# A transformer block: loops of pairs written out as one program over three stack buffers

## What was changed

All loops are written out: one list of steps for the whole run, from which each engine takes its own. Projections are made two pairs ahead, over the batches' borders too, into one of three stack buffers. The value products of four query tiles go into one bank, where the product with [high | ones | low] values is split in two that add up in the same columns, so that VectorE evacuates them with one reciprocal and one multiplication. Work banks are two for maxima and transposes and two for the long products. The next batch's x is normalised and quantised beside the w2 and value products of the batch before it, not in the pairs.

```diff
--- before.py
+++ after.py
...
-PAIR_ORDER = """
-    proj x now proj now proj now proj now st st proj now st now proj st now st proj pv now st
-    proj now st pv st proj now st proj proj now x proj x pv proj st proj st proj next proj pv st
-    next st next st next pv st next next st st pv st xt xt next pv next next xt pv next ot ot ot
-    ot next
-""".split()
-LAST_ORDER = """
-    x now now x now now now x st now st now st now st now st pv st st now st now pv st xt xt xt
-    pv st st st pv st st pv st st pv st st ot ot pv pv ot ot
-""".split()
-def pair_steps(with_next, with_x):
...
+def proj_tail(g, n):
+    return [("pe", g, n), ("ph", g, n), ("stk", g, n)]
+def phase(g):
+    b, p = divmod(g, PAIRS)
+    out = []
+    for s in range(2 * NU):
+        h, u = divmod(s, NU)
+        if s == 0 and p > 0:
+            out += [("lo", g - 1, 1, NU - 1), ("mneg", g, 1)]
+        if s == 0 and 1 <= p <= 6 and g + 3 < G:
+            out.append(("wl", g + 3))
+        if s == 0 and p == 6:
+            out.append(("wo0", b))
+        if p == 5 and b + 1 < B and s in (8, 16):
+            out.append(("xsl", b + 1, s // 16))
+        if s == NU:
+            out.append(("mneg", g + 1, 0))
+        if s == 1 and p > 0:
+            out.append(("mt", g, 1))
+        if s == NU + 1 and g + 1 < G:
+            out.append(("mt", g + 1, 0))
+        if g + 1 < G:
+            out.append(("max", g + 1, h, u))
+        out.append(("st", g, h, u))
+        if s > 0:
+            out.append(("lo", g, (s - 1) // NU, (s - 1) % NU))
+        if s == 1 and p > 0:
+            out.append(("ml", g, 1))
+        if s == NU + 1 and g + 1 < G:
+            out.append(("ml", g + 1, 0))
+        if g + 2 < G:
+            if s % 4 == 0 and s > 0:
+                out += proj_tail(g + 2, s // 4 - 1)
+            if s < 16:
+                out.append(("proj", g + 2, s // 4, s % 4))
+        if s == 1 and p > 0:
+            out.append(("pv", g - 1, 1, 1))
+        if s == 3 and p > 0:
+            out += [("pvo", g - 1, 1, 1), ("ot", g - 1, 1)]
+        if s == 4:
+            if p > 0:
+                out.append(("otl", g - 1, 1))
+            out.append(("pv", g, 0, 0))
+        if s == 6:
+            out.append(("pvo", g, 0, 0))
+        if s == 10:
+            out.append(("pv", g, 0, 1))
+        if s == 12:
+            out.append(("pvo", g, 0, 1))
+        if s == 13:
+            out.append(("pv", g, 1, 0))
+        if s == 15:
+            out += [("pvo", g, 1, 0), ("ot", g, 0)]
+        if s == 16:
+            out.append(("otl", g, 0))
+    return [x for x in out if x[0] != "mneg" or x[1] < G]
+def values(b):
+    out = []
+    for i in range(2 * NT):
+        c, t = divmod(i, NT)
+        if i == NT:
+            out.append(("ones", b))
+        out.append(("v", b, t, c))
+        if b + 1 < B:
+            k = (b + 1) * NT + i // 2
+            if i % 2 == 0:
+                out += [("xf", k), ("xsw", k)]
+                if i // 2 + 2 < NT:
+                    out.append(("xl", k + 2))
+                if i >= 2:
+                    out += [("xb", k - 1), ("xqw", k - 1)]
+                if i // 2 + 1 < NT:
+                    out.append(("xs", k + 1))
+            else:
+                if i // 2 + 1 < NT:
+                    out.append(("xq", k + 1))
+                else:
+                    out += [("xb", k), ("xqw", k)]
+        if b == 0 and i % 2 == 1:
+            g, n = divmod(i // 2, 4)
+            out += [("proj", g, n, s) for s in range(SEGS)] + proj_tail(g, n)
+            if n == 3:
+                out.append(("wl", g + 2))
+        if b == 0 and 9 <= i < 15:
+            for j in range(3 * (i - 9), 3 * (i - 9) + 3):
+                out.append(("max", 0, j // NU, j % NU))
+            if i == 11:
+                out.append(("mneg", 0, 0))
+            if i == 12:
+                out += [("mt", 0, 0), ("ml", 0, 0)]
+            if i == 14:
+                out.append(("mneg", 0, 1))
+        if b == 0 and i == 15:
+            out += [("mt", 0, 1), ("ml", 0, 1)]
+    return out
+def ffn(b):
+    out = []
+    for t in range(NT):
+        for c in range(2):
+            out.append(("ffn", b, t, c))
+        if t == 3 and b + 1 < B:
+            k = (b + 1) * NT
+            out += [("xl", k), ("xl", k + 1), ("xs", k)]
+        if t == 6 and b + 1 < B:
+            out.append(("xq", (b + 1) * NT))
+    return out + [("wl", PAIRS * b + (2 if b else 0)), ("wl", PAIRS * b + (3 if b else 1))]
+def outputs(b):
+    g = PAIRS * b + PAIRS - 1
+    more = b + 1 < B
+    out = [("lo", g, 1, NU - 1)] + [("mneg", g + 1, 1)] * more
+    out += [("dl", b), ("outp", b, 0, 0), ("pv", g, 1, 1), ("dl2", b)] + [("mt", g + 1, 1), ("ml", g + 1, 1)] * more
+    out += [("outp", b, 0, 1), ("pvo", g, 1, 1), ("ot", g, 1), ("otl", g, 1)]
+    for half in range(2):
+        for t in range(NT):
+            out.append(("out", b, half, t))
+        if more:
+            out.append(("wv", b + 1, half))
+    return out
+def whole():
+    out = ffn(0) + values(0)
+    for b in range(B):
+        for p in range(PAIRS):
+            out += phase(PAIRS * b + p)
+        out += outputs(b)
+        if b + 1 < B:
+            out += ffn(b + 1) + values(b + 1)
+    return out
+PROG = whole()
...
+        slot = [s_r[:, 0:4096], s_r[:, 4096:8192], wo_r[:, 0:4096]]
...
+        WK = [ctx.enter_context(nc.psum_tensor(f"work{i}", [T, CH], fp32)) for i in range(2)]
+        AC = [ctx.enter_context(nc.psum_tensor(f"long{i}", [T, CH], fp32)) for i in range(2)]
...
-            with eng.Fori(0, B - 1) as b:
...
-            with eng.Fori(0, PAIRS // 2 - 1) as j:
...
-                                    pe.matmul(bank[:, o:o + 2 * D + 1], P[:, pu, 0, q:q + T],
-                                              V[:, kb, head, 0:2 * D + 1], start=(kb == 0), stop=False,
-                                              skip_group_check=True)
-                                    ins = pe.matmul(bank[:, o:o + D + 1], P[:, pu, 1, q:q + T],
-                                                    V[:, kb, head, 0:D + 1], start=False, stop=(kb == qt),
-                                                    skip_group_check=True)
-                            ins.then_inc(pv_full, 1)
...
+                    pe.wait_ge(st_free, st_number(g, h, 0) + (NU if half else 3))
+                    for i in range(4):
+                        qt = 4 * half + i
+                        o = i * (D + 1)
+                        for kb in range(qt + 1):
+                            pu, q = block_at(kb, qt)
+                            pe.matmul(PV[:, o:o + D + 1], P[:, pu, 0, q:q + T], V[:, kb, head, 0:D + 1],
+                                      start=(kb == 0), stop=False, skip_group_check=True)
+                            pe.matmul(PV[:, o:o + D], P[:, pu, 0, q:q + T], V[:, kb, head, D + 1:2 * D + 1],
+                                      start=False, stop=False, skip_group_check=True)
+                            ins = pe.matmul(PV[:, o:o + D + 1], P[:, pu, 1, q:q + T], V[:, kb, head, 0:D + 1],
+                                            start=False, stop=(kb == qt), skip_group_check=True)
+                    ins.then_inc(pv_full, 1)
...
-                        elif kind == "pv":
-                            n = a * 4 + c
-                            src = PV[:, 0:2 * (2 * D + 1)].rearrange("p (i w) -> p i w", i=2)
-                            v.wait_ge(o_done, gp * 8 + n + 1)
-                            v.wait_ge(pv_half, gp * 8 + n + 1)
-                            v.reciprocal(pv_rec[:, n % 2, :, :], src[:, :, D:D + 1])
-                            v.tensor_tensor(pv_num[:, n % 2, :, :], src[:, :, 0:D], pv_lo[:, n % 2, :, :],
-                                            ALU.add).then_inc(pv_free, 1)
...
+                elif kind == "pvo":
+                    g, h, half = at
+                    n = pv_number(g, h, half)
+                    v.wait_ge(pv_full, n + 1)
+                    if h == 0 and g >= 1:
+                        v.wait_ge(wrk_full, WRK["ot", g - 1, half] + 1)
+                    me.step(v.reciprocal(pv_rec[:, :, :], PV4[:, :, D:D + 1]))
+                    v.tensor_tensor(ost[:, 4 * half:4 * half + 4, h * D:(h + 1) * D], PV4[:, :, 0:D],
+                                    pv_rec[:, :, :].to_broadcast((T, 4, D)), ALU.mult).then_inc(pv_free, 1)
...
```

More of the change, by code:

```diff
@@ L50 @@
 ]
+NU = len(ST_UNITS)
 PROJ_UNITS = [(1, 0), (0, 0), (0, 1), (1, 1)]
-MAX_NEEDS = {0: [(0, 64), (1, 64)], 2: [(0, 128)], 6: [(1, 128)]}
-NU = len(ST_UNITS)
 SEGS = 4
+W_ORDER = [NT * m + i for m in (2, 1, 0, 3) for i in range(NT)]
+W2_EVERY = 3
+SHIFT = 32768.0
+NEG = -1.0e30
 def block_at(kb, qt):
@@ L112, in first_steps @@
[L112 to L132, removed]
@@ L135, in has_hi @@
[L135 to L165, removed]
@@ new lines @@
+WRK = numbered(x for x in PROG if x[0] in ("max", "mt", "ot"))
+PRO = numbered([("bias",)]
+               + [y for t in range(NT + 1)
```

(173 more changed lines are left out.)

1033 lines of the change are left out of this document (458 added, 575 removed).

## What the kernel has to compute

```python
B, S, H = 4, 1024, 1024            # 16 heads of 64
xn = layernorm(x)                  # x (4, 1024, 1024) float32
q, k, v = split(xn @ W_qkv.T + b_qkv)
scores = where(causal, -inf, q @ k.T / 8)        # per head
attn = softmax(scores) @ v
ffn = dequant(fp8(xn * scale)) @ dequant(fp8(input2 * scale1))   # 1024 x 1024
out = x + (attn @ W_out.T + b_out) + ffn
```

## Where the time went without the edit

| engine | busy us | share | instructions |
| --- | --- | --- | --- |
| PE (TensorE) | 2348.9 | 86% | 15,681 |
| DVE (VectorE) | 1448.8 | 53% | 2,928 |
| ACT (ScalarE) | 1041.9 | 38% | 1,961 |
| POOL (GpSimd) | 666.4 | 24% | 620 |

### Its profile

How to read it: one execution, slowest core, us unless ns; L and a number is a source line. 1 busy time by engine, 2 the same in 40 slices (tenths; PEclk the granted TensorE clock), 3 DMA queues, 4 the chain that set the end, 5 groups by cost and what they waited for, 6 DMA issues and landing times.

```text
span 2740.1 us, 47359 instructions
## 1 busy us (share of the span) xinstructions
PE 2348.9 (86%) x15681; PEld 1263.1 (46%) x15681; DVE 1448.8 (53%) x2928; ACT 1041.9 (38%) x1961; POOL 666.4 (24%) x620
## 2 busy tenths in 40 slices
PE   1155999889889999889979999898979999989979
PEld 1143445545544445445544445454544445555544
DVE  6753237777841127667751227676761225666641
ACT  1142016556630016546640015564650014555540
POOL 5573203323320203322411202232331101111100
PEclk9556999999989999999989999999989999999999
DMA  7358412232263502232263612223244511221122
GB/s 272 135 213 316 171 34 72 64 98 69 61 265 112 191 29 73 69 94 67 59 235 120 220 35 65 66 70 94 58 176 179 213 33 40 53 63 44 42 92 92
DMA packets 139105, 305.14 MB, mean 111 GB/s; under 512 B 17516, under 2 KB 66692, under 8 KB 138884
## 3 DMA queue, kind: packets, MB, share of 16 engines
q1 hardware_dynamic: 136836, 302.06, 32.6%
q10 hardware_dynamic: 2048, 0.27, 0.1%
HBM read 174.08 MB, written 77.59 MB: 92 GB/s over the span
## 4 chain that ended last, share of the span: by engine, by line
PE 61%; issue 10%; ACT 7%; DVE 7%; DMA 7%; POOL 6%; SPq 1%; DVEq 0%; ACTq 0%; POOLq 0%
PE work L605 25%; PE proj L605 21%; ACT scores L868 3%; DMA ffn_part<-stack_region 3%; PE pv L714 3%; PE work L629 3%; PE scores L692 2%; PE scores L694 2%; ACT p_region L867 2%; POOL wo_region L1205 2%; PE pv L717 2%; POOL wo_region L1206 2%; DMA wqk_region<-in_L_ffn_input_dram 1%; DMA stack_region<-qk_stage 1%; DVE wo_region L906 1%
## 5 line engine op out<-in xcount | busy, mean ns | idle before, releaser
L605 PE MATMUL proj<-xs_region,wqk_region 128*128 128x512 f16 x3072 | 740.2, 383 | 26.9 <-issue 25.9
L1135 DVE TENSOR_TENSOR p_region<-scores,p_region 128x512 f16<-128x512 f32 x576 | 393.8, 688 | 233.2 <-ACT scores L868 229.4
L605 PEld LDWEIGHTS proj<-xs_region,wqk_region 128*128 128x128 f16 x3072 | 288.4, 98 | 348.3 <-issue 39.3
L867 ACT ACTIVATE p_region<-scores,scalars 128x512 f16<-128x512 f32 x576 | 405.0, 703 | 94.4 <-PE scores L698 69.3
L1075 DVE TENSOR_REDUCE max_parts<-work 128x1 f32<-128x512 f32 (+3 forms) x768 | 398.1, 549 | 35.3 <-PE work L633 21.5
L868 ACT ACTIVATE scores<-scores,scalars 128x512 f32<-128x512 f32 x576 | 391.2, 679 | 0.0
L605 PE MATMUL work<-wo_region,ot_region 128*128 128x512 f16 x1536 | 341.4, 386 | 5.0 <-DVE ot_region L1166 3.8
L605 PE MATMUL work<-ot_region,xs_region 128*128 128x512 f16 x1536 | 340.7, 379 | 0.0
L714 PE MATMUL pv<-v_region,p_region 128*128 (+1 forms) x2304 | 249.0, 226 | 79.4 <-DVE p_region L1135 62.6
L840 ACT ACTIVATE v_region<-work,scalars 128x512 f16<-128x512 f32 x64 | 44.0, 688 | 690.7 <-PE work L605 690.7
L1250 POOL TENSOR_TENSOR qk_stage<-wo_region,qk_stage 128x512 f16<-128x512 f32 x128 | 147.9, 1156 | 628.7 <-ACT qk_stage L824 628.7
(11 more groups left out here) (110 smaller groups left out, 2464.5 us busy)
## 6 DMA issues: line engine op xcount, KB each, us to landing
wqk_region<-w_split SPq DMA_DIRECT2D x64, 512.0 KB, 4.7
stack_region<-qk_stage SPq DMA_DIRECT2D x256, 128.0 KB, 2.4
wo_region<-in_L_attn_x_dram SPq DMA_DIRECT2D x32, 512.0 KB, 5.5
x_split<-wo_region SPq DMA_DIRECT2D x32, 512.0 KB, 2.7
w_split<-wo_region SPq DMA_DIRECT2D x32, 512.0 KB, 2.9
stack_region<-in_L_attn_x_dram SPq DMA_DIRECT2D x32, 512.0 KB, 10.3
xs_region<-x_split SPq DMA_DIRECT2D x4, 4096.0 KB, 22.1
ot_region<-w_split SPq DMA_DIRECT2D x16, 1024.0 KB, 11.9
```

The source lines that it names most:

```text
L605: ins = pe.matmul(bank[:, :], stationary(a, k), moving(b, k), start=(k == 0 and i == 0), stop=(k == n - 1 and i == 2))
L867: act.activation(P[:, c, 0, :], ST[n % 3][:, :], ACT.Exp, scale=s_("e_s"))
L1135: v.tensor_tensor(P[:, c, 1, :], ST[n % 3][:, :], P[:, c, 0, :], ALU.subtract).then_inc(st_free, 1)
```

## Expected

The prediction took TensorE to bound the kernel: 2,733 us less 140 of waits and 13 from pipelining the first tiles, plus 25 for the split value product, gives 2,605 us, range 2,550 to 2,680 us.

## On the chip

New time over old: 1.0036, so close to no change.

The kernel after takes 2,746.3 us (median of 20 runs, 2,742.3 to 2,750.3) against 2,733.9 us for the kernel before (median of 20). The ratio is 1.0036, with a 95% interval of 1.0023 to 1.0050: slower by 0.36%. The prediction was 2,605 us with a range of 2,550 to 2,680 us.

What follows compares the result with a forecast made beforehand.

Steps and rivals of the forecast that it cites:

- the 213 us of idle time behind the prologue: TensorE's idle time after the first 300 us; the new order was to remove about 140 us of it.
- the changes of batch: Between batches: with the run's last two pairs and the quantiser, 60 to 80 us of idle time were to stay.
- the one for the last probability tile: TensorE's wait before the value product for that tile's low half, 62.6 us; to be moved further from its consumer.
- the one for stack transfers: Forecast only as TensorE's waits for small transfers and evacuations, without a size; to be moved further from their consumer.
- the turns of the loops: TensorE idle where a loop turns over, for nothing the profile shows, 25.9 us; the change removes the loops.
- the maxima's bank: TensorE's wait for this bank, 26.6 us; the change was to move it further from its consumer.
- the busy time as fixed: TensorE's 2,227 us of work after the first 300 us was to stay, since no products are removed.
- the quantiser: GpSimd's 8.7 us per tile beside two value products of 10.3 us; counted within the 60 to 80 us that stay.
- The first tiles: At the start of the run: pipelining them was to give 10 to 15 us more, 13 in the sum.
- The split value product: 129 columns become 65 and 64, 2,304 more instructions: nearly free, or 20 to 30 us back; 25 in the sum.
- The strongest way to the slower side: Each of three short value products holds TensorE 0.06 us: 207 us more, about 2,790 us; chance of any slower result 0.08.

## Afterwards

### Why the prediction was wrong

**The measured outcome and its main cause.** The change made the kernel slower, 2,746.3 instead of 2,733.9 us. The largest loss is that its new list of steps leaves the last two of the 18 score steps of a pair without projections. At the second of them TensorE needs a work bank that VectorE frees only after the low half of the transposed output, and has nothing else to do: 2.33 us in each of 30 pairs and 1.1 us in one, 71 us. With the same kernel and only the projections spread over these steps it took 2,639.7 us, 107 us less and 3.6% faster than before the change. So this one placement cost more than the change gained.

**The step that failed.** The prediction said that the change takes every wait away from its consumer, that about 140 of the 213 us of idle time behind the prologue would go, and that what remains would lie in the changes of batch. Measured behind the first 300 us, the idle time went from 213.1 to 210.3 us. Of the four waits that the prediction named, three did go: the one for the last probability tile (62.6 us), the one for stack transfers (20.5 us) and the turns of the loops (25.9 us) went to 0.4 us together. The fourth, for the maxima's bank, rose from 26.6 to 33.8 us. But a sum of waits that go is no sum of the idle time that goes: the new order was not walked through step by step for waits of its own. In the stages of values and pairs the idle time fell from 194.0 to 159.7 us only, and with the w2 products it rose from 29.6 to 62.3 us, with the output products from 4.4 to 26.6 us. Where the gap of each pair lies could have been read from the new list: 16 segments of projection stand in steps 0 to 15, and steps 16 and 17 hold one maxima and one score unit each. The first of the two gives TensorE 0.98 us of work behind an output transpose, while ScalarE and then VectorE have to empty its bank. VectorE also has the evacuation of a projection, 0.8 us, ahead of it in its queue; that this alone could be moved was not tried.

**A term that was missing: the clock.** The prediction took the busy time as fixed. In the kernel after, the granted clock is 1.00 up to the gap, and in 20 of 26 pairs it is at half for some 3.5 us or more from the end of the gap on or soon after. With ten useless products written into the gap of 2.33 us the clock of a pair is 1.00, and the kernel with these products, 320 in all, took 2,724.6 us, 0.7% or 20 us less than without them. That is what the half clock costs in time. Of the 107 us of the moved projections these 20 us are the clock; the rest is waiting. Their busy time fell by more, from 2,343.4 to 2,300.7 us for the same instructions, because a pair at half clock is busy for longer and idle for less. The Trainium skill (TensorE: Matmul & The Clock Gate, "What's actually happening") says that this clock gate has two levels, chosen by how busy the engine has been recently; the distance of 512-column products in the trace, 0.22 or 0.43 us, agrees. That the whole busy time stayed nearly what it was, 2,348.9 us before and 2,343.4 us after, is a net: the split of the value product alone raised it by 20 us in the kernel before, and what lowered it again was not taken apart.

**Second cause: VectorE parked beside the w2 products.** The prediction allowed 60 to 80 us for changes of batch, the last pairs and the quantiser together, without a place for it. In the w2 stage VectorE waits up to 10.9 us for an x tile that was loaded after the fourth row tile. In the first batch it also waits 3.3 us for the last stored weights and then fills six small regions for 6.3 us. Evacuations of the w2 products stand queued behind. TensorE lost 61.9 us to it, and the four w2 stages grew from 151.4 to 181.0 us. Loading the two tiles three row tiles earlier and doing the fills after the stage brought 39 us (2,707.8 us). Of the 61.9 us, 23.8 us stayed, 18.7 us of them in the first batch, where VectorE and ScalarE wait for an earlier weight tile to be stored. Both repairs together gave 2,599.4 us. That this is within 6 us of the 2,605 us of the prediction is chance: against the kernel before, TensorE is idle for 92 us less and busy for 49 us less, where the prediction had 153 us less of waiting and 25 us more of work.

**The first tiles.** The prediction put 13 us into the sum for a better pipelined start. The first w2 product starts at 235.5 instead of 242.3 us, so it was 7 us.

**The quantiser.** It was taken as nearly harmless, 8.7 us of GpSimd per tile against 10.3 us of two value products. In later batches that held (8.8 us of waits in all). In the first batch, where maxima share VectorE's queue, it did not: the small reciprocal deviation stands behind the 8.1 us quantisation in GpSimd's queue, VectorE waits 6.4 us for it, and TensorE waited 11.3 us twice, 31.4 us in all for maxima in that batch. Putting the small operation first was no cure: 2,789.9 us, since each tile then took 16.0 us. These 31 us stay open; no order that avoids them was found.

**The split value product.** The prediction counted 0 to 30 us and put 25 us into the sum. With the kernel before and only the product of 129 columns split into 65 and 64, the time went from 2,739.5 to 2,751.9 us, 13 us by the ratio. The mechanism (columns set the pace, weight loads stay hidden) was right and the term was half as large. The strongest way to the slower side named in the prediction, short products as dear as whole ones, is refuted by it: the kernel did end slower, but for another reason. The Trainium skill (TensorE: Matmul & The Clock Gate, "Wait — 56ns, not 53.3ns?") gives a warm product its columns at 2.4 GHz and about 2.5 ns more. An estimate from that page is 29.6 ns for 65 columns; the trace has 0.03 us.

**What stays open.** The output stages grew from 345.5 to 381.0 us. Some of it is work that moved in there (the last value products and transposes of a batch, 13 us more of busy time). 26.6 us are idle time, 16.7 us of it in waits for the stored w2 products, which are loaded late (one long wait in each of three batches). That was only read from the trace and not tried.

### What to carry to other kernels

When steps are put into a new order, write down for every step how much the bounding engine has to do until the next bank it needs is free, not only which old waits go; filler work belongs exactly where a short step follows a bank that two other engines empty in turn. Price a gap of TensorE at its length plus the half clock that may follow it: here 2.33 us cost about 3.3 us in most pairs, and only the 2.33 us in 6 of 26. An engine with one queue must not be parked at a distant transfer while cheap evacuations stand behind it: ask for the data earlier, or put the step that needs it later.

### What the runs showed of the hardware

A gap of 2.33 us once in 47 us was enough to halve TensorE's granted clock for some 3.5 us, but not every time. Of 26 pairs with the same gap and the same work, 18 had a mean clock of 0.96, 2 had 0.93 and 6 had 1.00. The clock did not always fall at the same point either: at 532 us it fell 0.9 us after the work had resumed, and at 676 us the first product behind the gap already took 0.61 instead of 0.39 us. Ten products in place of the gap, which left 0.17 us of it, kept the clock at 1.00.

VectorE's normalisation of 128x1024 float32 took 812 ns when GpSimd was idle and 2,636 ns when GpSimd's operation on another tile had started just before; GpSimd's next operation, which began while the normalisation still ran, took 2.68 instead of 2.34 us. The Trainium skill (SBUF — State Buffer, "Who interferes with whom") says that such a VectorE instruction can need a pair of ports that it shares with GpSimd and is then blocked by the one that came first. Both longer durations agree with it.
